# The shift of the text rows moved to GpSimd from the sixth step, and three stacking transfers of W1 moved into units 0 and 1

## The diff under test

From jj = 5 on, VectorE's multiplication writes straight into the store buffer `tout`, and GpSimd adds beta there in place; the stores then wait for GpSimd. GpSimd's add of step jj - 1 stands ahead of its rstd of step jj. ScalarE's mean subtraction waits for the multiplication instead of the shift. The three stacking transfers that ScalarE issued in steps 8, 9 and 10 are issued in the second stage, in unit 0 (chunk 5) and unit 1 (chunks 2 and 4).

```diff
-STACK_PARTS = {(0, 3): 1, (0, 4): 4, (1, 3): 2}
+STACK_PARTS = {(0, 3): 1, (0, 4): 4, (0, 5): 0, (1, 2): 3, (1, 3): 2, (1, 4): 5}
+BETA_ON_POOL = 5
...
             def store_text(jj, par):
-                wait_apart(sp, (s_to, jj + 1))
+                if jj < BETA_ON_POOL:
+                    wait_apart(sp, (s_to, jj + 1))
+                else:
+                    wait_apart(sp, (s_tb, jj - BETA_ON_POOL + 1))
...
+            def beta_added(jj):
+                pool.wait_ge(s_tmul, jj + 1)
+                pool.wait_ge(s_gb, 16 * 2)
+                x = tout[:, jj % 2]
+                p_.tensor_tensor(x, x, tbet.unsqueeze(1).to_broadcast([TT, 4, D]), ALU.add).then_inc(s_tb, 1)
...
             for jj in range(2, JJ):
+                if jj > BETA_ON_POOL:
+                    beta_added(jj - 1)
                 text_rstd(jj)
                 if jj + 4 < JJ:
                     gather(jj + 4)
+            beta_added(JJ - 1)
...
             def mean_off(jj):
                 act.wait_ge(s_tneg, jj + 1)
-                wait(act, s_to, jj)
+                if jj <= BETA_ON_POOL:
+                    wait(act, s_to, jj)
+                else:
+                    wait(act, s_tmul, jj)
...
-                if jj >= 8:
-                    act.wait_ge(s_wc, 1)
-                    stack_part((0, 3, 5)[jj - 8])
...
                 dve.wait_ge(s_trs, jj + 1)
+                if jj >= BETA_ON_POOL:
+                    wait(dve, s_todma[par], use_count(jj, par))
                 for bb in range(4):
                     x = normed()[:, bb // 2, D * (bb % 2):D * (bb % 2) + D]
-                    last = v_.scalar_tensor_tensor(out=x, in0=x, scalar=trs[:, bb:bb + 1],
+                    out = tout[:, par, bb] if jj >= BETA_ON_POOL else x
+                    last = v_.scalar_tensor_tensor(out=out, in0=x, scalar=trs[:, bb:bb + 1],
                                                    in1=tgam, op0=ALU.mult, op1=ALU.mult)
...
-                if old:
+                if old and jj <= BETA_ON_POOL:
                     shifted(jj - 1, 1 - par)
...
             scaled(10, 0)
-            shifted(10, 0)
```

More of the change, by code:

```diff
@@ L367, in build @@
         s_tmv, s_tve, s_trs, s_tn = sem("text_moments"), sem("text_var_eps"), sem("text_rstd"), sem("text_normed")
-        s_tmul, s_to = sem("text_scaled"), sem("text_ready")
+        s_tmul, s_to, s_tb = sem("text_scaled"), sem("text_ready"), sem("text_biased")
         s_todma = [sem("text_stored0"), sem("text_stored1")]
```

## The computation

```python
# 64 samples, 16 image rows and 77 text rows each, 192 wide
h_img = einsum('bnd,ed->bne', patches, W) + b
emb = (W_word[ids] + W_pos[pos] + W_type[...] + W_match_tok[...] + W_match_ent[...]
       + W_sf_tok[...] + W_sf_ent[...] + W_etype[...] + W_atype_ent[...])
h_txt = (emb - mean) * rsqrt(var + 1e-12) * gamma + beta     # the shift is "+ beta"
h = concatenate([h_img, h_txt], axis=1)
h = h + attention(layernorm(h))
# feed-forward: 8 subspaces, the best 4 of 64 memories of each, W1 gathered by gates
z = einsum('nd,sdr->nsr', layernorm(h), P)
h1 = gelu(einsum('nsr,nskrh->nskh', z, W1[sidx, topi]) + b1[sidx, topi])
h = h + gelu(comb @ G1 + g1b) @ G2 + g2b
```

## Baseline

| | |
|---|---|
| time, median of two | 1390.62 us (1387.41 to 1393.82) |
| profiled execution, own time | 1385.12 us |
| its span | 1383.4 us |
| mean granted TensorE clock | 0.956 |
| busy in the span: PE, DVE, ACT, POOL | 1228.8, 1101.5, 1086.2, 998.8 us |
| 60 to 75 us: DVE, POOL busy; DMA share | 12.92, 11.61 us; 0.92 |
| 92 to 107 us: DVE, POOL busy; DMA share | 12.38, 2.53 us; 0.85 |
| first load of the second stage issued | 111.59 us |

### Profiler output for the unedited kernel

One profiled execution on the slowest core, in us unless ns is written; L12 is line 12 of the kernel. 1 busy time (PEld: TensorE's weight loads), 2 busy tenths in 40 slices (PEclk: granted clock), 3 DMA queues, 4 the chain that ended last, 5 costly groups with the idle time before them and its releaser, 6 DMA issues.

```text
span 1383.4 us, 34221 instructions
## 1 busy us (share of the span) xinstructions
PE 1228.8 (89%) x12232; PEld 625.2 (45%) x12232; DVE 1101.5 (80%) x3370; ACT 1086.2 (79%) x2696; POOL 998.8 (72%) x713
## 2 busy tenths in 40 slices
PE   2943799999999999868999999999999999999996
PEld 2942566666666666523343333333343333333332
DVE  5682488888888888957888888888888888888884
ACT  0243467777777667549999999999999999999994
POOL 7741367656775676637888888788888888888884
PEclk7975899999999999969999999999999999999998
DMA  9663312222322222143313322232413223232410
GB/s 274 161 133 74 60 49 84 67 67 74 99 65 68 73 94 67 51 114 88 71 44 86 68 59 65 57 76 53 97 46 90 64 58 65 57 81 51 95 39 12
DMA packets 95705, 107.06 MB, mean 77 GB/s; under 512 B 12772, under 2 KB 92668, under 8 KB 95254
## 3 DMA queue, kind: packets, MB, share of 16 engines
q1 hardware_dynamic: 86576, 94.95, 26.3%
q10 hardware_dynamic: 6848, 6.13, 2.6%
q0 software_dynamic: 2112, 3.79, 1.1%
HBM read 67.88 MB, written 33.71 MB: 73 GB/s over the span
## 4 chain that ended last, share of the span: by engine, by line
PE 21%; ACT 19%; DVE 13%; issue 3%; POOL 1%; SPq 1%; DMA 0%; POOLq 0%; DVEq 0%
ACT ring L1025 12%; DVE arena L1488 11%; PE ring L1741 9%; PE code L1775 9%; ACT arena L1037 6%; PE ring L1794 2%; PE ring L1785 1%; DVE arena L1496 0%; PE code L1662 0%; DMA gate_scales<-arena 0%; ACT arena L1033 0%; POOL arena L764 0%; SPq L611 0%; DVE arena L1273 0%; POOL arena L772 0%
## 5 line engine op out<-in xcount | busy, mean ns | idle before, releaser
L1488 DVE TENSOR_TENSOR arena<-ring,arena 128x496 f32<-128x496 f32 x1008 | 611.8, 668 | 123.4 <-ACT ring L1025 118.7
L827 POOL TENSOR_TENSOR arena<-arena 128x992 f32<-128x992 f32 x264 | 611.5, 2329 | 121.4 <-ACT arena L1037 111.5
L1025 ACT ACTIVATE ring<-ring 128x496 f32<-128x496 f32 x1008 | 544.5, 686 | 18.6 <-PE ring L1741 18.6
L1741 PE MATMUL ring<-arena,w_stack 99*32 99x496 bf16 x6144 | 424.9, 376 | 24.9 <-DVE arena L1488 18.0
L1775 PE MATMUL code<-arena,w_pad 128*32 128x496 f32 x3072 | 389.5, 580 | 8.3 <-DVE arena L1496 8.0
L1741 PEld LDWEIGHTS ring<-arena,w_stack 99*32 99x32 bf16 x6144 | 163.5, 95 | 400.9 <-DVE arena L1488 220.0
L1037 ACT ACTIVATE arena<-ring 128x992 f32<-128x992 f32 x252 | 283.4, 1125 | 0.8 <-PE ring L1741 0.7
L1592 PE MATMUL ring<-arena 96*128 96x372 f32 x384 | 136.3, 493 | 1.8 <-ACT arena L939 0.9
L1775 PEld LDWEIGHTS code<-arena,w_pad 128*32 128x32 f32 x3072 | 97.5, 110 | 59.7 <-DVE arena L1488 22.5
L764 POOL TENSOR_TENSOR arena<-arena 128x372 f32<-128x372 f32 x96 | 91.7, 986 | 32.9 <-DVE arena L1330 32.7
L1592 PEld LDWEIGHTS ring<-arena 96*128 96x128 f32 x384 | 72.1, 195 | 62.9 <-ACT arena L947 15.7
(11 more groups left out here) (143 smaller groups left out, 1418.1 us busy)
## 6 DMA issues: line engine op xcount, KB each, us to landing
arena<-gates SPq DMA_DIRECT2D x48, 496.0 KB, 6.6
gates<-arena SPq DMA_DIRECT2D x16, 744.0 KB, 11.5
arena<-h_scratch SPq DMA_DIRECT2D x32, 279.0 KB
arena<-z_parts SPq DMA_DIRECT2D x144, 62.0 KB, 2.6
h_scratch<-arena SPq DMA_DIRECT2D x16, 279.0 KB
z_parts<-arena SPq DMA_DIRECT2D x48, 93.0 KB, 2.1
arena<-h_scratch SPq DMA_DIRECT2D x12, 372.0 KB
out_h<-arena SPq DMA_DIRECT2D x12, 372.0 KB
```

The costliest lines, as they stand in the source:

```text
L827: p_.tensor_tensor(spaces[quad % SPACES][:, j:j + 2], hid[:, POOL_DUOS.index(duo) % 2], gst[:, block // EB, j:j + 2], ALU.mult).then_inc(s ...
L1025: a_.activation(product, product, ACT.Gelu_apprx_tanh).then_inc(s_hid, 1)
L1488: v_.tensor_tensor(spaces[quad % SPACES][:, j + p], duo_bank(duo, p), gst[:, block // EB, j + p], ALU.mult).then_inc(s_gat, 1)
L1741: mm = t_.matmul(bank[32 * q:32 * q + 32], w1s[:, x + 32 * q:x + 32 * q + 32], zst[:, o, j + p], start=True, stop=True)
```

## A guess before measuring

GpSimd, not VectorE, was taken to set the pace mid-stage, with TensorE holding the table sum later. The sum was 1390.6 + 1.7 (embedding stage) + 0.4, some 1392.7 us; predicted 1392 us, range 1386 to 1397 us.

## Timing with the edit

New time over old: 1.0131, so slower.

| kernel | median, us | ratio to before (95% interval) |
|---|---|---|
| before | 1390.62 (1387.41 to 1393.82) | |
| changed | 1406.86 (1406.84 to 1406.88) | 1.0131 (1.0094 to 1.0168) |

The account below looks back on a forecast made before the run.

Parts of the forecast that it names:

- the step that failed: Units 0 and 1: moved stacking transfers share the DMA engines with row loads that have some slack, costing 0 to 1 us.
- What the transfers took from the stores they left: Last eight text stores, issued over 7.83 us beside three stacking transfers: about 1.2 us taken back with the transfers gone.
- The price: Text steps: GpSimd's add of 768 elements in a partition estimated at 1.8 us, from 2.33 us for 992 elements.
- hold up the rstd among the last gathers: Two adds ahead of GpSimd's rstd move the multiplication of step 7 from 82.8 to about 86.4 us.
- the recovery behind the gathers: After the gathers GpSimd has room: step 8's statistics follow 0.9 us sooner after the multiplication; W1 rest starts 2.7 us late.
- The mis-sized term: Last steps: rstd behind the add, last shift 1.8 us on GpSimd against VectorE's 0.96; last rows about 2.9 us late.
- the 1.7 us predicted: End of the embedding stage: about 1.7 us later, with 1.2 us taken back against last rows 2.9 us late.
- Nothing is passed on to the tiles: Tiles, after the embedding stage and units: no effect of the change is passed on to them.
- The strongest way to the other side: Stores end the stage, stacking costs them 4 us or more, GpSimd's add hides: about 1388 us; no separate chance given.

## Looking back

### Why the prediction was wrong

The forecast was 1392 us, a change hard to tell from none, with 1386 to 1397 us as its range. Measured were 1406.86 us.

- **The main cause, and the step that failed.** The prediction said that in units 0 and 1 the moved stacking transfers share the DMA engines with row loads that have some slack, for 0 to 1 us. There was next to no slack: VectorE already waited 4.23 and 0.79 us for these two loads. Three transfers of 512 KB now stand ahead of each of two loads, which land 13.7 and 15.2 us after their issue instead of 8.8 and 7.3 us; VectorE's statistics wait for them, and between the operation ahead and the statistics the lag grows by 5.64 and 8.79 us. With the transfers moved alone the kernel took 1401.4 us against 1389.2 us; with only the shift moved, 1394.2 us; with the same number of transfers issued in the units but a sixteenth of the moved bytes, 1394.6 us. So what the moved transfers carry costs some 12 us, over two thirds of the loss; the last of these runs shrinks bytes and rows alike and doesn't tell them apart. A part of it comes behind the waits, as TensorE's matmuls run at a lower granted clock there (0.74 against 1.00 between the statistics of unit 3 and the first MAX8).
- This could have been read before the change. VectorE already idled 4.23 us for the load of unit 2, with two stacking transfers issued 4 to 6 us ahead of it: a load that ends a wait has no slack, and here what was laid beside it was paid in full. The forecast took the slack from no row.
- **What the transfers took from the stores they left** was priced about right: 1.2 us predicted, 1.0 us in the trace of the changed kernel and 1.0 us with the transfers moved alone. The reading behind it was loose. The last eight stores were issued over 7.83 us, but beside the last of the three stacking transfers only (issued at 102.66 us; the others at 90.79 and 97.02), and most of that stretch was waiting for rows: with the transfers moved alone it was still 6.86 us.
- The loads are issued on SyncE's queue and the stackings on ScalarE's, yet they slow each other. The Trainium skill, DMA: Bandwidth & Descriptors, under "Issuing engines are not separate DMA queues", says that transfers run on the same 16 DMA engines and interleave whatever engine started them; the traces agree, with 8.8 us becoming 13.7 us for the load of unit 2.
- **GpSimd's add.** The price was right: 1.8 us estimated, 1.81 us measured. That it would hold up the rstd among the last gathers was right too: the multiplication of step 7 was put 3.6 us late, and it is 3.7 us late once the 1.8 us by which the changed trace ran late from the start are taken off. So was the recovery behind the gathers: the multiplication of step 10 is 3.50 - 1.82 = 1.7 us late.
- **The mis-sized term.** The last rows were put 2.9 us late and are 6.95 - 1.82 = 5.1 us late. The forecast gave the last add 1.8 us; it took 4.37 us, because VectorE was at its last two subtractions of the W1 split, which the forecast put at nothing. With VectorE held back until the add was done it took 1.80 us and the kernel 1390.8 us instead of 1394.2. The Trainium skill, SBUF — State Buffer, under "Who interferes with whom", says that a VectorE instruction with two SBUF inputs contends with a GpSimd instruction that reads SBUF, through a port pair that one of them holds alone. The trace agrees: VectorE's subtractions end at 109.54 + 2.27 = 111.81 us, and the add ends 1.67 us later. By its record the add began at 109.11 us, ahead of the second subtraction at 109.54 us, and still ended behind it, so the order of the recorded starts doesn't tell which of the two goes first.
- So the embedding stage ends 5.97 - 1.82 = 4.2 us late instead of the 1.7 us predicted, and with the shift alone the kernel measured 5 us more.
- **What was right about the rest.** Nothing is passed on to the tiles: the lag is 21.5 us at the first MAX8, at 205.67 us, and 21.7 us at the end. The strongest way to the other side, that the stores alone end the stage and VectorE's saving remains, did not happen: the stacking traffic cost the stores 1.0 us and not 4, and GpSimd's rstd and its last add stand ahead of the stores.

### What to carry to other kernels

Before moving a transfer out of a busy stage, look at what the new place loads: if an engine there already idles for a DMA, as VectorE did for 4.23 us, what is put ahead of that load can be paid in full, even from another queue: 1 MB more ahead of a load of 279 KB, or a third transfer of 512 KB behind two, brought its landing from 7 to 9 us after its issue to 14 to 15 us. Work taken from an engine that isn't the limit bought nothing here, and cost where it landed ahead of an operation that others wait for: two adds of 1.8 us ahead of GpSimd's rstd pushed a multiplication by 3.7 us. An add on GpSimd is priced by what VectorE runs beside it too; one wait that kept the two apart gave 2.6 us of the add back.

### What the runs showed of the hardware that was not expected

A VectorE instruction can be held open by GpSimd's add as well. The negation of the means, 0.17 us in the late steps of the kernel before, is recorded with 2.35 us here and ends at 78.41 us, where the add that began at 76.55 us ends at 78.36 us (timelines of VectorE, then of GpSimd, in the changed kernel):

```profile
76.06 2.35 DVE L1212 TENSOR_SCALAR arena<-arena 112x4 f32<-112x4 f32 x1
```

```profile
76.55 1.81 POOL L708 TENSOR_TENSOR arena<-arena 112x768 f32<-112x768 f32 x1
```

Three more negations in this trace take 0.42 us and end 0.03 us behind the end of an add:

```profile
91.18 0.42 DVE L1212 TENSOR_SCALAR arena<-arena 112x4 f32<-112x4 f32 x1
```

```profile
89.76 1.81 POOL L708 TENSOR_TENSOR arena<-arena 112x768 f32<-112x768 f32 x1 [1.56 <-DVE arena L1171]
```

With the transfers moved alone, and so no adds on GpSimd, all the late ones take 0.17 us. What held the one at 76.06 us before the add began isn't shown. In a profile such a stop looks like busy time and not like a wait.

In the longer waits for the row loads TensorE's granted clock was lower for longer. In these windows of the kernel before and of the changed one, the first from the load's issue to its landing (after the length come the busy times of PE, PEld, DVE, ACT and POOL, then the granted clock, where 1.00 is 2.4 GHz, the DMA share and GB/s), it is 0.71 before and 0.54 after, and 0.79 against 0.67 in the stretch behind. TensorE idled 8.27 us in one piece ahead of its matmuls at 158.92 us in the changed kernel, and 3.97 us ahead of the same ones (149.43 us) before:

```profile
139.00:148.00 9.00, 4.88 (x58) 3.36 (x58) 1.96 (x10) 2.40 (x8) 0.00 (x0) 0.71 0.58 89
148.00:160.00 12.00, 10.06 (x24) 4.88 (x24) 7.98 (x28) 4.04 (x27) 9.56 (x12) 0.79 0.06 18
```

```profile
143.60:157.40 13.80, 5.53 (x58) 3.18 (x58) 1.81 (x9) 2.35 (x8) 0.00 (x0) 0.54 0.73 96
157.40:169.00 11.60, 9.72 (x21) 5.12 (x22) 8.04 (x28) 2.80 (x18) 8.29 (x10) 0.67 0.06 18
```

Eight matmuls of L1658 in that stretch took 5.35 us against 4.51 us before (L1643), so a part of the 0.92 us by which the lag grew between the two loads is the lower clock. The same holds behind the load of unit 3. From its statistics to the first MAX8 the clock is 1.00 before and 0.74 after:

```profile
173.10:184.10 11.00, 10.19 (x35) 5.72 (x34) 7.89 (x28) 5.82 (x24) 9.14 (x12) 1.00 0.16 46
```

```profile
192.30:205.60 13.30, 11.66 (x32) 7.12 (x33) 8.18 (x28) 5.80 (x24) 9.16 (x11) 0.74 0.10 33
```

Eight matmuls of L1658 in it took 4.96 us against 3.09 us before (L1643), 1.87 us more, where the lag grew by 2.33 us.

The changed trace was also 1.8 us late at step 5, ahead of all that the change touches; its first sum of words waited 5.14 us for a gather where it had waited 3.77 us. The four other kernels have the sum of step 5 at 62.54 to 65.30 us, so that start differs from one execution to the next by more than this; why is left open.
